# Attention scores on 32-row groups, each weight read once and rounded on ScalarE, x1 kept apart from its normalised rows

**Trace summary.** How to read it: one execution, slowest core, us unless ns; L and a number is a source line. 1 busy time by engine, 2 the same in 40 slices (tenths; PEclk the granted TensorE clock), 3 DMA queues, 4 the chain that set the end, 5 groups by cost and what they waited for, 6 DMA issues and landing times.

```text
span 400.2 us, 8025 instructions
## 1 busy us (share of the span) xinstructions
PE 350.3 (88%) x2174; PEld 262.5 (66%) x2195; DVE 221.0 (55%) x589; ACT 147.9 (37%) x296; POOL 199.4 (50%) x284
## 2 busy tenths in 40 slices
PE   3799999999997987968899669999999999999940
PEld 3588889888886876844566446666666666666630
DVE  1876776767779777544768404444444444444420
ACT  1135455454444443222533214333433344334410
POOL 7836658568474678862177732333333333333330
PEclk9999999999998898557999959999999999999995
DMA  6915577583856465452257433333333333333226
GB/s 192 369 29 158 151 242 222 164 248 94 260 165 188 159 187 160 158 160 67 40 123 185 122 66 51 59 53 56 55 62 54 53 53 53 53 53 53 40 29 220
DMA packets 38819, 49.06 MB, mean 123 GB/s; under 512 B 4614, under 2 KB 29549, under 8 KB 38765
## 3 DMA queue, kind: packets, MB, share of 16 engines
q0 software_dynamic: 15728, 21.96, 25.6%
q1 hardware_dynamic: 22709, 26.75, 22.0%
q10 hardware_dynamic: 360, 0.08, 0.1%
HBM read 35.98 MB, written 14.90 MB: 127 GB/s over the span
## 4 chain that ended last, share of the span: by engine, by line
PE 53%; DMA 14%; POOL 12%; issue 7%; DVE 7%; SPq 3%; ACT 1%; POOLq 0%; DVEq 0%; ACTq 0%
PE score_banks L943 8%; PE score_banks L949 7%; PE score_banks L945 7%; POOL sorted_rows L487 7%; DMA wh_sb<-in_L_ffn_W_dram 4%; PE bank L943 4%; PE bank L945 4%; PE bank L949 4%; PE bank L918 3%; PE bank L968 3%; DMA accumulator<-probsT,ids 3%; PE score_banks L836 3%; PE bank L932 2%; DMA w_piece<-in_L_ffn_W_dram 2%; PE bank L801 2%
## 5 line engine op out<-in xcount | busy, mean ns | idle before, releaser
L496 POOL DMA_INDIRECT accumulator<-probsT,ids x39 | 61.0, 1565 | 123.2 <-ACT probsT L742 116.1
L1319 DVE TENSOR_TENSOR small_area<-bank,hTh 128x512 bf16<-128x512 f32 x39 | 27.0, 691 | 83.8 <-ACT hTh L733 83.8
L943 PE MATMUL score_banks<-wh_sb,xTh 128*128 x156 | 57.1, 448 | 1.3 <-DVE small_area L1307 1.2
L707 ACT COPY probsT<-bank 128x512 f32<-128x512 f32 (+1 forms) x50 | 28.7, 575 | 67.8 <-PE bank L901 51.7
L949 PE MATMUL score_banks<-wh_sb,small_area 128*128 x156 | 48.9, 394 | 0.0
L945 PE MATMUL score_banks<-low_area,xTh 128*128 x136 | 43.6, 390 | 1.6 <-issue 0.2
L918 PEld LDWEIGHTS bank<-vblock,probsT 128*128 128x128 f32 x320 | 43.5, 203 | 1.9 <-issue 0.3
L918 PE MATMUL bank<-vblock,probsT 128*128 128x34 f32 (+1 forms) x320 | 43.2, 278 | 0.1
L487 POOL DMA_INDIRECT sorted_rows<-rows,slot x32 | 33.1, 1035 | 12.9 <-issue 8.4
L742 ACT ACTIVATE probsT<-bank,weight 128x256 f32<-128x256 f32 x39 | 18.5, 475 | 53.9 <-DMA accumulator<-probsT,ids 21.2
L730 ACT ACTIVATE wqo_sb<-score_banks 128x512 f32<-128x512 f32 x39 | 23.4, 599 | 31.9 <-PE score_banks L949 31.8
(11 more groups left out here) (170 smaller groups left out, 653.0 us busy)
## 6 DMA issues: line engine op xcount, KB each, us to landing
w_piece<-in_L_ffn_W_dram SPq DMA_DIRECT2D x48, 256.0 KB, 3.8
wh_sb<-in_L_ffn_W_dram POOLq DMA_DIRECT2D x24, 512.0 KB, 5.7
probs<-sorted_rows SPq DMA_DIRECT2D x39, 130.0 KB, 2.1
accumulator<-rows SPq DMA_DIRECT2D x16, 128.0 KB, 1.9
rows<-in_x_dram SPq DMA_DIRECT2D x2, 896.0 KB, 8.0
sorted_rows<-w_piece SPq DMA_DIRECT2D x9, 130.0 KB
accumulator<-probsT,ids POOLq DMA_INDIRECT x39, 3.8
sorted_rows<-rows,slot POOLq DMA_INDIRECT x32, 3.6
```

Source lines behind the costliest of these rows:

```text
L496: pool.indirect_dma_start(out=acc, out_offset=bass.IndirectOffsetOnAxis(ap=ids[:, j:j + 1].bitcast(U32), axis=0), in_=y_sb[j % 2], in_offs ...
L707: act.copy(probsT[:, c0:c1, :].rearrange("p k n -> p (k n)"), bank_p[(3 * other + g) % 2][:, (c0 - 4 * g) * P:(c1 - 4 * g) * P]).then_inc( ...
L943: pe.matmul(psum, high[:, k, :], wh_sb[:, bass.ds(e, 1), c, n:n + width], start=k == 0, stop=False)
L1319: dve.tensor_tensor(hTl.rearrange("p k n -> p (k n)"), hT_psum, hTh.rearrange("p k n -> p (k n)").bitcast(F32), ALU.subtract).then_inc(hTl ...
```

**Old kernel.**

- time, median of 3 runs: 401.44 us (400.44 to 402.54)
- the profiled execution: 401.95 us, span 400.2 us
- mean granted TensorE clock: 0.931
- TensorE busy: 350.3 us (88%)
- VectorE busy: 221.0 us (55%)
- GpSimd busy: 199.4 us (50%)
- ScalarE busy: 147.9 us (37%)
- read from / written to memory: 35.98 / 14.90 MB

**Reference program.**

```python
def layer(x, ctx, g_xattn, g_ffn, Wq, bq, Wk, bk, Wv, bv, Wo, bo, Wg, W1, W2, W3):
    # x: 2 x 1024 x 256, ctx: 2 x 77 x 256, 16 heads of 16, 8 experts of 256 -> 512 -> 256, all f32
    q, k, v = heads(layernorm(x) @ Wq + bq), heads(ctx @ Wk + bk), heads(ctx @ Wv + bv)
    o = softmax(q @ k.T / sqrt(16)) @ v
    x = x + tanh(g_xattn) * (merge(o) @ Wo + bo)          # x1
    n = layernorm(x)
    top_vals, top_idx = top_k(n @ Wg, 2)
    p = softmax(top_vals)
    for e in range(8):                                    # only tokens that chose e count
        u = n @ W1[e]
        x = x + tanh(g_ffn) * weight_of(p, top_idx, e) * ((u * sigmoid(u) * (n @ W2[e])) @ W3[e])
    return x
```

**Change tried.** The scores of a tile are eight products on groups of 32 of the contraction rows (two heads each), into four PSUM banks, instead of four products on all 128 rows into three. Maxima are one reduction. `load_high` goes: ScalarE rounds each loaded piece into the high part (`round_weights`), and GpSimd makes two of three low pieces in a step, VectorE one. x1 has two buffers of its own (`x1_kept`), and its normalised rows are written once, straight into `rows`, from where TensorE transposes them; `keep_rows` goes. The transposes of the attention output and of the next tile's normalised x share a bank and one evacuation. The store of x1 is issued after two pieces of the weights. The eps tile goes. VectorE divides and projects in the step of the values. On TensorE the attention loop is written out.

```diff
...
-    HEADS_HALF = P // HD
+    ROWS = 32
+    PAIR = ROWS // HD
+    GROUPS_OF_ROWS = P // ROWS
+    GROUP_HEADS = HEADS // GROUPS_OF_ROWS
...
-    BANK_HEADS = 6
...
-    LOOP_A = (6, 12)
+    LOOP_A = (6, 10)
...
-    BEHIND_MAX = {12: [("top", 0, 0)], 13: [("slots", 0, 0)], 15: [("tables", 0, 0)]}
-    BEHIND_SUB = {12: [("top", 0, 1)], 13: [("slots", 0, 1), ("weights", 0)], 15: [("tables", 0, 1)], 16: [("tables", 0, 2)]}
+    BEHIND_MAX = {11: [("top", 0, 0)], 13: [("slots", 0, 0)], 15: [("tables", 0, 0)]}
+    BEHIND_SUB = {11: [("top", 0, 1)], 13: [("slots", 0, 1), ("weights", 0)], 15: [("tables", 0, 1)], 16: [("tables", 0, 2)]}
...
-        bank = [stack.enter_context(nc.psum_tensor(f"bank{i}", [P, 512], F32)) for i in range(6)]
-        score_banks = stack.enter_context(nc.psum_tensor("score_banks", [P, 2, 512], F32))
+        bank = [stack.enter_context(nc.psum_tensor(f"bank{i}", [P, 512], F32)) for i in range(4)]
+        score_banks = stack.enter_context(nc.psum_tensor("score_banks", [P, GROUPS_OF_ROWS, 512], F32))
...
-        x_sb = x1 = rows[:, :, 0:D]
+        x_sb = rows[:, :, 0:D]
+        x1_kept = sb("x1_kept", [P, 2, D])
...
             def normalise_x1(t):
                 p = t % 2
                 pool.wait_ge(stats_ready, t + 1)
-                pool.tensor_tensor(var2[:, p:p + 1], mv2[:, p, 1:2], eps[:, 0:1], ALU.add).then_inc(rstd2_ready, 1)
+                pool.tensor_scalar(mv2[:, p, 1:2], mv2[:, p, 1:2], EPS, None, ALU.add).then_inc(rstd2_ready, 1)
                 pool.wait_ge(rstd2_ready, 3 * t + 1)
-                pool.tensor_tensor(rstd2[:, t:t + 1], var2[:, p:p + 1], minus_half[:, 0:1], ALU.pow).then_inc(rstd2_ready, 1)
+                pool.tensor_tensor(rstd2[:, p:p + 1], mv2[:, p, 1:2], minus_half[:, 0:1], ALU.pow).then_inc(rstd2_ready, 1)
                 pool.wait_ge(rstd2_ready, 3 * t + 2)
-                pool.tensor_scalar(shift2[:, t:t + 1], mv2[:, p, 0:1], rstd2[:, t:t + 1], -1.0, ALU.mult, ALU.mult).then_inc(rstd2_ready, 1)
+                pool.tensor_scalar(shift2[:, p:p + 1], mv2[:, p, 0:1], rstd2[:, p:p + 1], -1.0, ALU.mult, ALU.mult).then_inc(rstd2_ready, 1)
                 pool.wait_ge(rstd2_ready, 3 * t + 3)
-
-                if t >= 1:
-                    pool.wait_ge(probsT_in_psum, chunk_groups(t + 2, 2))
-                pool.tensor_scalar(xg[:, :], x1[:, t, :], rstd2[:, t:t + 1], shift2[:, t:t + 1],
+                pool.tensor_scalar(rows[:, t, 0:D], x1_kept[:, p, :], rstd2[:, p:p + 1], shift2[:, p:p + 1],
                                    ALU.mult, ALU.add).then_inc(xg_ready, 1)
-
-            def keep_rows(t):
-
-                pool.wait_ge(acc_written, 16 * (t + 1))
-                pool.tensor_scalar(rows[:, t, 0:D], x1[:, t, :], rstd2[:, t:t + 1], shift2[:, t:t + 1],
-                                   ALU.mult, ALU.add).then_inc(rows_kept, 1)
...
-            def load_high(e):
-
-                if e >= 1:
-                    pool.wait_ge(w_high_loaded, 16 * 3 * e)
-                for w, at in ((w1[e], 0), (w2[e], 2), (w3[e], 4)):
-                    pool.dma_start(wh_sb[:, e, at:at + 2, :].rearrange("p c n -> p (c n)").rearrange(
-                        "p (k n) -> p k n", n=w.shape[1]), w.rearrange("(k p) n -> p k n", p=P)).then_inc(w_high_loaded, 16)
-
             def split_low(t):
-                e, at = (t - SPLIT[0]) // 2, t % 2 * 3 + 2
-                pool.wait_ge(w_high_loaded, 16 * 3 * (e + 1))
-                pool.wait_ge(w_piece_loaded[2], (t - SPLIT[0] + 1) * 16)
-                pool.tensor_tensor(wl_sb[:, e, at, :], w_piece[:, 2, :], wh_sb[:, e, at, :].bitcast(F32),
-                                   ALU.subtract).then_inc(w_low_ready[2], 1)
+                e = (t - SPLIT[0]) // 2
+                for k in (1, 2):
+                    at = t % 2 * 3 + k
+                    pool.wait_ge(w_high_ready[k], t - SPLIT[0] + 1)
+                    pool.tensor_tensor(wl_sb[:, e, at, :], w_piece[:, k, :], wh_sb[:, e, at, :].bitcast(F32),
+                                       ALU.subtract).then_inc(w_low_ready[k], 1)
...
@@ -564,19 +547,10 @@
                             normalise_x1(t - 3)
                         if t + 1 < TT:
                             residual(t + 1)
-
-                        late = range(15, 18)
-                        if 4 <= t < TT + 4 and t not in late:
-                            keep_rows(t - 4)
-                        if t == TT + 3:
-                            for u in late:
-                                keep_rows(u - 4)
                         if t + 2 < TT:
                             normalise_x(t + 2)
                         if SPLIT[0] <= t < TT:
                             split_low(t)
-                        if t % 2 == 1 and (t + 1) // 2 < E:
-                            load_high((t + 1) // 2)
                     if what == "A" and t == min(SCATTERS):
                         route_rows(0)
...
-                sp.dma_start(acc[row:row + P, :], x1[:, t, :]).then_inc(acc_written, 16)
+                sp.dma_start(acc[row:row + P, :], x1_kept[:, t % 2, :]).then_inc(acc_written, 16)
             for step in range(*SPLIT):
-                if step >= 3:
-                    store_x1(step - 3)
-
                 e, half = (step - SPLIT[0]) // 2, step % 2
                 for k in range(3):
                     n = (step - SPLIT[0]) * 3 + k
+                    if k == 2 and step >= 3:
+                        store_x1(step - 3)
                     if n >= 3:
...
+            def round_weights(t, index, parity, k):
+                act.wait_ge(w_piece_loaded[k], (t - SPLIT[0] + 1) * 16)
+                act.copy(wh_sb[:, bass.ds(index, 1), 3 * parity + k, :], w_piece[:, k, :].unsqueeze(1)).then_inc(w_high_ready[k], 1)
...
+                if middle(t, 1, TT + 1):
+                    evacuate_group(t, other, 0)
+                    evacuate_group(t, other, 1)
+                if middle(t, *SPLIT):
+                    round_weights(t, pair - 1, parity, 1)
+                if middle(t, 0, TT + 2):
+                    evacuate_oxT(t, 0 if middle(t, 2, TT + 2) else 1, 2 if middle(t, 0, TT - 1) else 1)
+                if middle(t, 1, TT + 1):
+                    evacuate_group(t, other, 2)
+                if middle(t, *SPLIT):
+                    round_weights(t, pair - 1, parity, 2)
+                if middle(t, 3, TT + 3):
+                    act.wait_ge(xgT_in_psum, t - 2)
+                    act.copy(probsT[:, PCH:PCH + DK, :].rearrange("p k n -> p (k n)"),
+                             bank_p[(3 * other + 2) % 2][:, 2 * P:4 * P]).then_inc(xgT_ready, 1)
                 if middle(t, 0, TT - 1):
                     bias_q(t + 1)
                 if middle(t, 0, TT):
                     act.wait_ge(shifted_ready, t + 1)
                     act.activation(shifted, shifted, ACT.Exp, scale=SQ).then_inc(probs_ready, 1)
-
-            evacuate_xnT(0, 0)
+                if middle(t, SPLIT[0] - 1, SPLIT[1] - 1):
+                    round_weights(t + 1, pair - 1 + parity, other, 0)
...
                         pe.wait_ge(shifted_ready, t)
-                    for m, h0, h1 in ((0, 0, 6), (0, 6, 8), (1, 8, 12), (1, 12, 16)):
-                        target = scores_last if h0 // BANK_HEADS == 2 else score_banks[:, h0 // BANK_HEADS, :]
-                        at = h0 % BANK_HEADS * KEYS
-                        half0 = m * HEADS_HALF
-                        ins = pe.matmul(target[:, at:at + (h1 - h0) * KEYS], qT[:, m, :],
-                                        kblock[:, parity, m, h0 - half0:h1 - half0, :].rearrange("p h k -> p (h k)"),
-                                        start=True, stop=True)
+                    for m in range(DK):
+                        for g in range(GROUPS_OF_ROWS):
+                            row, at = g * ROWS, m * PAIR * KEYS
+                            ins = pe.matmul(score_banks[:, g, at:at + PAIR * KEYS], qT[row:row + ROWS, m, :],
+                                            kblock[row:row + ROWS, parity, m, :, :].rearrange("p h k -> p (h k)"),
+                                            start=True, stop=True)
                     ins.then_inc(scores_in_psum, 1)
...
+                values(t, other, 4, 8)
+                if middle(t, 3, TT + 3):
+                    transpose_rows(t, other)
                 if middle(t, 0, TT - 1):
                     project_q(t + 1, other)
                 if isinstance(t, int) and t == 0:
                     spread_values(1)
-                values(t, other, 4, 8)
-                if middle(t, 2, TT + 1):
+                values(t, other, 8, PCH)
...
-                pe.wait_ge(oT_ready, t - 1)
+                pe.wait_ge(oxT_ready, t + 2)
+                if middle(t, 0, TT - 1):
+                    pe.wait_ge(q_ready, t + 2)
                 for k in range(DK):
-                    ins = pe.matmul(bank_o[:, D:2 * D], oT[:, k, :], wo_sb[:, k, :], start=k == 0, stop=k == DK - 1)
```

(193 more changed lines are left out.)

70 lines of the change are left out of this document (29 added, 41 removed).

**Forecast.** The prediction took TensorE to bound the attention stage and the row scatters to pace its end: 401.4 - 17 + 1 = 385.4 us. It predicted 385 us, with 8 chances in 10 between 373 and 397 us.

**Effect.** The kernel now needs 2.7% less time.

The changed kernel took 391.29 us (median of 4 runs, 390.04 to 402.33) against 401.19 us before, a ratio of 0.9733 (0.9673 to 0.9793). The forecast was 385 us with 373 to 397 us.

A forecast was written before the change was run, and what follows sets the result against it.

The forecast's parts named there:

- TensorE sets the attention step, and the quicker scores shorten it from 8.7 to 7.4 us: Attention stage: TensorE bounds; scores fall from 2.18 to an estimated 0.9 us, so 1.3 us less a step.
- About 13 of 16 steps show the gain, 17 us: Attention stage: about 13 of 16 steps can show the 1.3 us gain, 17 us; the last will not.
- The scatters' stretch gives 1 us back: From 150 to 175 us: row scatters pace; GpSimd splits two weight pieces a step at 1.32 us each, 1 us lost.
- Reading each weight once is worth nothing in the middle steps: Middle of the attention stage: the removed 5.7 us weight loads hide behind TensorE, so nothing is counted for them.
- The rest of the step stays: Attention stage: TensorE's work in a step other than the scores stays, so a step should take 7.4 us.
- The strongest way to the other side: Attention steps: ScalarE waits for weight pieces; a ring of 9.5 us instead of 7.4 gives 414 us; slower had chance 0.08.

**Why the forecast of 385 us was too low by 6 us, and its mechanism right.**

The main cause of the 9.9 us gained is the scores on row groups. Sixteen score instructions over 32 rows each take 0.74 us of TensorE at full clock, and the same sixteen over all 128 rows take 2.10 us. With only that put back, the kernel took 404.97 us, 13.7 us more than the changed kernel's 391.29 (the kernel before was at 401.12 and 401.19 us beside them). In the profiles 8.5 of these us lie in steps 3 to 11, at full clock in both. The rest of the change by itself gained nothing: that kernel spent 7.5 us more than before in the first three steps, where its clock fell.

- **TensorE sets the attention step, and the quicker scores shorten it from 8.7 to 7.4 us.** Held. Steps 3 to 11 went from 8.55 to 7.41 us apart, so 1.14 us less and not the forecast 1.3. The scores were taken at 0.9 us and are 0.74, which is 1.44 us less than before; the rest of the step grew by the difference. The Trainium skill, in "TensorE: Matmul & The Clock Gate" under "Why this matters for your kernels", says that products of 32 contraction rows gain by running at once in different row groups, a single one taking as long as one over 128 rows. The trace agrees, since one score instruction has a median of 0.291 us over 32 rows and 0.294 us over 128, and sixteen of the former fit into 0.74 us. The Trainium skill's page "TensorEngine Tiling (Array Packing)" (Gotcha 1: PSUM Pressure) has different row tiles write to different PSUM banks; the change has four, and no run here tried fewer.
- **About 13 of 16 steps show the gain, 17 us.** This is the term that failed. It counted the first three steps at 3.9 us of gain (3 x 1.3), and they lost 5.6 us: the granted clock was 0.50 from 19 to 39 us, where it was 1.00 before, and the sum had no term for that. The eight steps from 3 to 11 gave 9.1 us, and everything from step 11 to the end 6.7 us more, together 15.8 us. With TensorE's idle gaps before step 1 filled by transposes that nothing reads, the clock stayed at 1.00 in the profiled execution, the first three steps took 21.40 us (1.6 less than before), and that execution took 382.93 us. Of the 8.3 us between its span and that of the changed kernel's first profile, 7.3 lie in these steps; of the 5.6 us between it and a repeat of the changed kernel on the same chip, 3.6. So in the first profile the fall of the clock is enough to account for the missing 6 us. On that chip the changed kernel took 390.37 us against 406.01 before, a ratio of 0.9647 (0.9558 to 0.9736), where the forecast amounts to 0.960 and the first comparison gave 0.9733 (0.9673 to 0.9793), so the size of the miss is itself not sharp. That filling gets them back is shown in this one profile only: of the four executions one more was quick (385.42 us), and two took 395.99 and 397.00 us. Row groups are not needed for the fall: with the scores on all rows the clock fell too, and steps 0 to 3 took 30.54 us. The Trainium skill says in "TensorE: Matmul & The Clock Gate", Part 1, that the clock follows how busy TensorE has been lately; the profile with the filled gaps agrees with it. Why the kernel before kept its clock with similar gaps is open.
- **Part of the near agreement is luck.** The steps from 11 on were taken at two gains of 1.3 us less the 1 us lost, 1.6 us in all, and gave 6.7. Steps 11 to 14 alone went from 31.42 us at a mean granted clock of 0.89 to 24.07 us at 1.00. At most 3.5 us of that, an estimate from 0.11 of 31.42 us, are a fall of the clock in the kernel before; what makes the rest was not taken apart. This gain covered about half of what the early steps missed.
- **The scatters' stretch gives 1 us back, because GpSimd splits a second weight piece.** The size was about right (from the first scatter of the first half of the tiles to the last 31.40 us before and 32.51 after), the reason did not show: with one piece given back to VectorE this stretch took 32.71 us and the kernel 395.11 us. Giving that work back is no remedy.
- **Reading each weight once is worth nothing in the middle steps.** Held: with the scores on all rows and everything else of the change in place, these steps took 8.47 us against 8.55, although 36.5 MB were moved and not 49.1. The chain before put 4.1% of the span on these loads, in two waits from 48 to 56 and from 100 to 108 us, and TensorE was busy 24.79 of the 25 us from 50 to 75 us all the same: a share in the chain is no wait of the bounding engine.
- **The rest of the step stays.** Nearly. From step 7 on, the steps are 7.56 us apart and not 7.26, and the chain runs there in a ring of projection, x1, normalisation on GpSimd and transposes of its rows; over steps 7 to 11 this is 1.2 us.
- **The strongest way to the other side: ScalarE held up by the pieces in a ring of 9.5 us.** It did not come. ScalarE waited 5.7 us for pieces in all, and they landed in 2.7 us instead of 3.8, also with the scores back on all rows; the wide loads beside them were gone in both.

**What to carry to other kernels.**

Where a block-diagonal product fills only a small part of the contraction rows and TensorE sets the pace, cut it into groups of 32 rows, each with its own bank: here that took the product from 2.10 to 0.74 us. A change can come with a lower clock at a place that a forecast from full-clock steps leaves out, so read the granted clock of the first steps before and after. Where it falls, transposes that nothing reads, put into idle gaps, are worth a try; here they held the clock in the profiled execution, and two of four executions took 396 and 397 us all the same. Price a saved transfer by the waits of the engine that sets the pace and not by its share in the chain.

**What the runs showed of the hardware that was not expected.**

- The granted clock was 0.50 for 20 us in one profile of the changed kernel and for about 10 us in another, with TensorE busy all the while (3.94 and 4.00 of 4 us). With 52 added transposes, 7.6 us of work put where TensorE would mostly have waited, it was 1.00 throughout the early steps of the one profile taken.
- Weight loads run side by side in row groups too: loads of 32 rows have a median of 0.185 us, nearly as long as one of 128 rows (0.190 us), so sixteen are 2.96 us end to end, yet these and their products fit into 0.74 us.
- Taking 1.3 us of work a step from GpSimd did not shorten the stretch from the first to the last scatter of the first half of the tiles: 32.71 us against 32.51, in which GpSimd was busy 24.99 us and not 27.22.
